# Splitting the QKV and late W1 weights into fp32r parts, with the weights of W1 as the moving operand

### What is the reference?

```python
# x: (4, 128, 512), ctx: (4, 2048, 256), all fp32
x = x + xattn(layernorm(x), ctx)          # 16 heads of 32
x = x + causal_attn(layernorm(x))         # 8 heads of 128
y = layernorm(x)
for i in range(6):                        # DEPTH
    y = attn_layer(shift_tokens(y), Wqkv[i], ...) + y
    y = ffn_layer(shift_tokens(y), ...) + y
x = x + y

def attn_layer(x, Wqkv, qs, ks, Wo):      # Wqkv: 512 x 3072, 16 heads of 64
    q, k, v = split(x @ Wqkv)
    q, k = rotary(l2norm(q) * qs), rotary(l2norm(k) * ks)
    return softmax(mask(q @ k.T * 8)) @ v @ Wo      # Wo: 1024 x 512

def ffn_layer(x, g, b, W1, b1, W2, b2):   # W1: 512 x 2730, W2: 1365 x 512
    a, gate = split(layernorm(x, g, b) @ W1 + b1)
    return a * gelu(gate) @ W2 + b2
```

### What does the change do?

The ring of slots goes from 19 to 12; the seven buffers that are freed keep the rounded part of a weight chunk. For layers 1 to 5 the six QKV chunks, and for all layers the last four chunks of W1 (`g1`, `h1`, `g2`, `h2`), are split: ScalarE copies a half chunk (128x1024) to fp32r (`high`), VectorE subtracts that from the weights (`low`), and both also split the transposed activations. Each of these products is then three fp32r matmuls (high by high, high by low, low by high) in place of an fp32 one. W1 becomes the moving operand in all its products, its biases enter by a matmul of a chosen row, GELU and the product with the gate take one instruction per chunk, and TensorE transposes the hidden rows (`turn`), which ScalarE copies into `hid`. The splitting steps are put into the lists of ScalarE and VectorE, and the order of some other steps changes. In the names `("high", a, c, h)` and `("low", a, c, h)`, `a` is 1 for the next layer, `c` is the chunk and `h` its half.

```diff
-SLOTS = 19
+SLOTS = 12
...
-ATTENTION_PE = (("product", "k0"), ("product", "q0"), ("product", "k1"), ("turn", 0), ("product", "q1"), ("scores", 0),
+ATTENTION_PE = (("product", "k0"), ("product", "q0"), ("product", "k1"), ("product", "q1", ("turn", 0)), ("scores", 0),
     ("product", "v0"), ("turn", 1), ("product", "v1", ("turn_probs", 0), ("scores", 1)), ("values", 0), ("out", 0, 0),
     ("turn_probs", 1), ("out", 0, 1, ("values", 1)), ("out", 1, 1), ("out", 1, 0))
-FFN_PE = (("gate", 0), ("value", 0), ("gate", 1), ("value", 1), ("gate", 2), ("value", 2), ("out", 0), ("out", 1), ("out", 2))
+FFN_PE = (("gate", 0), ("value", 0), ("gate", 1), ("turn", 0), ("value", 1), ("gate", 2), ("turn", 1), ("value", 2),
+    ("out", 0), ("turn", 2), ("out", 1), ("out", 2))
 ATTENTION_TURNS = ("q0", "k0", "q1", "k1", "p0a", "p0b", "m0a", "m0b", "p1a", "p1b", "m1a", "m1b")
-ATTENTION_ACT = (("rows", 0), ("rows", 1), ("rows", 2), ("keys", 0), ("rows", 3), ("exp", 0, 0), ("exp", 0, 1),
-    ("values", 0), ("keys", 1), ("probs", 0), ("exp", 1, 0), ("values", 1), ("exp", 1, 1), ("probs", 1), ("mix", 1, 0))
-ATTENTION_DVE = (("straight", 0), ("sums", 0), ("floor", 0), ("rotate", 0), ("scale", 0), ("straight", 1), ("sums", 1),
-    ("floor", 1), ("rotate", 1), ("straight", 2), ("sums", 2), ("floor", 2), ("queries", 0), ("rotate", 2), ("scale", 1),
-    ("straight", 3), ("sums", 3), ("floor", 3), ("rotate", 3), ("max", 0, 0), ("negate", 0, 0),
-    ("max", 0, 1), ("negate", 0, 1), ("invert", 0, 0), ("divide", 0, 0), ("invert", 0, 1), ("divide", 0, 1),
-    ("queries", 1), ("probs", 0), ("max", 1, 0), ("negate", 1, 0), ("max", 1, 1), ("negate", 1, 1), ("mix", 0, 0), ("mix", 0, 1),
-    ("invert", 1, 0), ("divide", 1, 0), ("invert", 1, 1), ("divide", 1, 1), ("probs", 1), ("mix", 1, 1))
-ATTENTION_POOL = (("sines", 0), ("power", 0), ("sines", 1), ("sines", 2), ("power", 2), ("power", 1), ("sines", 3),
+ATTENTION_ACT = (("rows", 0), ("rows", 1), ("rows", 2), ("keys", 0), ("rows", 3), ("high", 0, 10, 0), ("high", 0, 10, 1),
+    ("exp", 0, 0), ("exp", 0, 1), ("values", 0), ("keys", 1), ("probs", 0), ("high", 0, 11, 0), ("exp", 1, 0), ("values", 1),
+    ("exp", 1, 1), ("high", 0, 11, 1), ("probs", 1), ("mix", 1, 0), ("high", 0, 12, 0), ("high", 0, 12, 1), ("high", 0, 13, 0),
+    ("high", 0, 13, 1))
+FFN_ACT = (("x_high",), ("high", 1, 0, 0), ("gelu", 0), ("high", 1, 0, 1), ("high", 1, 1, 0), ("high", 1, 1, 1), ("high", 1, 2, 0),
+    ("gelu", 1), ("high", 1, 2, 1), ("hidden", 0), ("high", 1, 3, 0), ("high", 1, 3, 1), ("gelu", 2), ("hidden", 1),
+    ("high", 1, 4, 0), ("high", 1, 4, 1), ("hidden", 2), ("high", 1, 5, 0), ("high", 1, 5, 1))
+ATTENTION_DVE = (("straight", 0), ("sums", 0), ("floor", 0), ("rotate", 0), ("straight", 1), ("sums", 1), ("floor", 1),
+    ("scale", 0), ("rotate", 1), ("straight", 2), ("sums", 2), ("floor", 2), ("queries", 0), ("rotate", 2),
+    ("straight", 3), ("sums", 3), ("floor", 3), ("max", 0, 0), ("negate", 0, 0), ("max", 0, 1), ("negate", 0, 1),
+    ("scale", 1), ("rotate", 3), ("invert", 0, 0), ("divide", 0, 0), ("queries", 1), ("invert", 0, 1), ("divide", 0, 1),
+    ("probs", 0), ("low", 0, 10, 0), ("max", 1, 0), ("negate", 1, 0), ("max", 1, 1), ("negate", 1, 1), ("mix", 0, 0),
+    ("mix", 0, 1), ("low", 0, 10, 1), ("invert", 1, 0), ("divide", 1, 0), ("invert", 1, 1), ("divide", 1, 1), ("probs", 1),
+    ("low", 0, 11, 0), ("mix", 1, 1), ("low", 0, 11, 1))
+FFN_DVE = (("x_low",), ("low", 0, 12, 0), ("low", 0, 12, 1), ("low", 0, 13, 0), ("low", 0, 13, 1), ("hidden", 0), ("low", 1, 0, 0),
+    ("low", 1, 0, 1), ("low", 1, 1, 0), ("low", 1, 1, 1), ("hidden", 1), ("low", 1, 2, 0), ("low", 1, 2, 1), ("hidden", 2),
+    ("low", 1, 3, 0), ("low", 1, 3, 1), ("low", 1, 4, 0), ("low", 1, 4, 1), ("low", 1, 5, 0), ("low", 1, 5, 1))
+ATTENTION_POOL = (("sines", 0), ("power", 0), ("sines", 1), ("power", 1), ("sines", 2), ("power", 2), ("sines", 3),
...
+    SPANS = ((0, 512, 0), (512, 512, 0), (1023, LASTW, 1))
+    SPAN_TILES = ((0, 1, 2, 3), (4, 5, 6, 7), (8, 9, 10))
...
+    slots = [slot[1:3] for slot in ring] + [words(f"chunk{i}") for i in range(SLOTS - len(ring))]
+    by_piece = lambda t: t.rearrange("p (t n) -> p t n", t=4)
+    raw, low_part = [by_piece(slot[0]) for slot in slots], [by_piece(slot[1]) for slot in slots]
+    high_part = [by_piece(slot[0]) for slot in ring]
+    HIGHS = len(high_part)
+    W1_SPLIT = (10, 11, 12, 13)
+    def is_split(g):
+        return g % NCH in W1_SPLIT or g >= NCH and g % NCH < C_WO
+    def split_no(g):
+        return sum(is_split(k) for k in range(g))
+    def high_slot(g):
+        return high_part[split_no(g) % HIGHS]
...
+            if l:
+                for h in range(2):
+                    act.wait_ge(turned.sem, turned.at(l, turn_no[f"x{h}"] + 1))
+                    nc.scalar.copy(x_hi[:, 2 * h:2 * h + 2], bank(f"x{h}")[:, 0:256].rearrange("p (k t) -> p k t", k=2)
+                                   ).then_inc(x_high.sem, 1)
...
+            def high(ahead, c, half):
+                g = (l + ahead) * NCH + c
+                if g >= DEPTH * NCH:
+                    return
+                act.wait_ge(slot_loaded[g % SLOTS], landed(g))
+                if split_no(g) >= HIGHS:
+                    before = next(k for k in range(g) if is_split(k) and split_no(k) == split_no(g) - HIGHS)
+                    act.wait_ge(chunk_done.sem, before + 1)
+                at = (slice(None), slice(2 * half, 2 * half + 2), slice(0, width(g)))
+                nc.scalar.copy(high_slot(g)[at], raw[g % SLOTS][at]).then_inc(chunk_high.sem, 1)
...
-                for t in hidden_tiles(j):
-                    r, cols = slice(0, hidden_rows_of(t)), slice(t % 4 * P, t % 4 * P + P)
-                    ins = nc.scalar.activation(gated[r, j % 2, cols], out_of(f"g{j}")[r, cols], ACT.Gelu, bias=gate_bias(l, t))
-                ins.then_inc(gelu_done.sem, 1)
-            for j in range(3):
-                gelu(j)
+                n = SPANS[j][1]
+                nc.scalar.activation(gated[:, j % 2, 0:n], out_of(f"g{j}")[:, 0:n], ACT.Gelu).then_inc(gelu_done.sem, 1)
+            def hidden_columns(j):
+                ts = SPAN_TILES[j]
+                full = [t for t in ts if t < FT - 1]
+                src = bank(f"h{j}").rearrange("p (k t) -> p k t", k=4)
+                act.wait_ge(turned.sem, turned.at(l, turn_no[f"h{j}"] + 1))
+                ins = nc.scalar.copy(hid[:, ts[0]:ts[0] + len(full)], src[:, 0:len(full)])
+                if len(full) < len(ts):
+                    ins = nc.scalar.copy(hid[0:FTAIL, FT - 1], src[0:FTAIL, len(full)])
+                ins.then_inc(turn_read_act.sem, 1)
+            def normed_high_part():
+                act.wait_ge(turn_read_act.sem, turn_read_act.at(l, TURN_ACT.index("n0") + 1))
+                act.wait_ge(turn_read_dve.sem, turn_read_dve.at(l, TURN_DVE.index("n1") + 1))
+                nc.scalar.copy(normed_hi[:], xt[:]).then_inc(normed_high.sem, 1)
+            run(FFN_ACT, {"x_high": normed_high_part, "gelu": gelu, "hidden": hidden_columns, "high": high})
...
+            for h in range(2):
+                ks, src = slice(2 * h, 2 * h + 2), bank(f"x{h}")[:, 0:256].rearrange("p (k t) -> p k t", k=2)
+                if l:
+                    dve.wait_ge(x_high.sem, x_high.at(l - 1, h + 1))
+                    nc.vector.tensor_tensor(x_lo[:, ks], src, x_hi[:, ks].bitcast(F32), ALU.subtract).then_inc(turn_read_dve.sem, 1)
+                else:
+                    turned_copy(l, f"x{h}", xt[:, ks], src)
...
+            def low(ahead, c, half):
+                g = (l + ahead) * NCH + c
+                if g >= DEPTH * NCH:
+                    return
+                dve.wait_ge(chunk_high.sem, 2 * split_no(g) + half + 1)
+                at = (slice(None), slice(2 * half, 2 * half + 2), slice(0, width(g)))
+                nc.vector.tensor_tensor(low_part[g % SLOTS][at], raw[g % SLOTS][at], high_slot(g)[at].bitcast(F32), ALU.subtract
+                                        ).then_inc(chunk_low.sem, 1)
...
             def hidden_rows(j):
                 dve.wait_ge(gelu_done.sem, gelu_done.at(l, j + 1))
                 dve.wait_ge(chunk_done.sem, chunk_done.at(l, unit_end[f"h{j}"]))
-                for t in hidden_tiles(j):
-                    r, cols = slice(0, hidden_rows_of(t)), slice(t % 4 * P, t % 4 * P + P)
-                    ins = nc.vector.scalar_tensor_tensor(out=hid[r, t], in0=out_of(f"h{j}")[r, cols], scalar=value_bias(l, t),
-                                                         in1=gated[r, j % 2, cols], op0=ALU.add, op1=ALU.mult)
-                ins.then_inc(hidden_ready.sem, 1)
-            for j in range(3):
-                hidden_rows(j)
+                after(dve, turned, l, turn_no[f"h{j - 2}"] + 1 if j >= 2 else turn_no[f"h{j + 1}"] + 1 - NT)
+                n = SPANS[j][1]
+                nc.vector.tensor_tensor(hrow[:, j % 2, 0:n], out_of(f"h{j}")[:, 0:n], gated[:, j % 2, 0:n], ALU.mult
```

(127 more changed lines are left out.)

19 lines of the change are left out of this document (11 added, 8 removed).

### What did one profiled run look like?

The page is one execution under the profiler, slowest core; times in us unless marked ns, Lnnn a source line. Parts: engine busy times, 40 slices in busy tenths (PEclk is TensorE's granted clock), DMA queues, the critical chain, the costliest instruction groups (busy, mean ns, idle before and its releaser), DMA issues.

```text
span 679.5 us, 10451 instructions; the slowest of 8 cores (672.1 to 679.5 us)
## 1 busy us (share of the span) xinstructions
PE 630.0 (93%) x4274; PEld 458.1 (67%) x4274; DVE 296.2 (44%) x537; ACT 201.6 (30%) x489; POOL 101.8 (15%) x103
## 2 busy tenths in 40 slices
PE   7997999989889999989999899998999989998898
PEld 5664688857535797447974579645796458954687
DVE  4578766663266311663117621174211742136421
ACT  4332265522025220251202521125211351113320
POOL 1400000000052000610006100070001700024010
PEclk9999999999889988879889998897988999898998
DMA  7501052154199999945686547773477636600000
GB/s 234 153 12 52 0 156 96 65 171 140 42 308 315 306 316 317 291 119 184 207 276 211 172 136 243 245 248 127 144 246 234 243 125 192 205 17 1 1 1 8
DMA packets 65825, 111.42 MB, mean 164 GB/s; under 512 B 6130, under 2 KB 18118, under 8 KB 65780
## 3 DMA queue, kind: packets, MB, share of 16 engines
q1 hardware_dynamic: 65780, 110.77, 51.6%
HBM read 110.63 MB, written 0.13 MB: 163 GB/s over the span
## 4 chain that ended last, share of the span: by engine, by line
PE 53%; ACT 8%; DVE 6%; POOL 4%; issue 3%; ACTq 0%; POOLq 0%; DVEq 0%
PE proj L1495 22%; PE proj L1643 19%; ACT prob L1221 5%; PE score L1495 4%; POOL rnorm L1291 2%; PE proj L1483 2%; POOL turned_half L1283 2%; PE turnb L1584 1%; PE turnb L1571 1%; PE score L1562 1%; DVE prob L1384 1%; DVE qkv_rows L1328 1%; DVE rowmax L1365 1%; ACT xt L1242 1%; DVE ss L1344 1%
## 5 line engine op out<-in xcount | busy, mean ns | idle before, releaser
L1283 POOL TENSOR_TENSOR turned_half<-straight,cur_tab 128x512 f32<-128x512 f32 x24 | 37.9, 1581 | 228.0 <-ACT straight L1205 227.8
L1643 PE MATMUL proj<-xt,ring_raw 128*128 128x128 f32 (+1 forms) x568 | 69.4, 288 | 2.1 <-ACT xt L1242 2.1
L1643 PEld LDWEIGHTS proj<-xt,ring_raw 128*128 128x128 f32 (+1 forms) x568 | 68.5, 201 | 3.0 <-issue 3.0
L1430 DVE SCALAR_TENSOR_TENSOR hid<-proj,by_column,straight 128x128 f32<-128x128 f32 (+1 forms) x66 | 18.7, 344 | 116.5 <-PE proj L1643 116.5
L1495 PE MATMUL proj<-chunk,xt 128*128 128x512 f32 x120 | 61.1, 656 | 1.0 <-ACT xt L1189 0.9
L1221 ACT ACTIVATE prob<-score,negmax,rnorm 128x128 f32<-128x128 f32 x96 | 42.7, 464 | 45.1 <-DVE negmax L1373 45.1
L1643 PE MATMUL proj<-xt,ring_hi_as 128*128 128x128 f32 (+1 forms) x424 | 54.5, 298 | 0.7 <-ACT xt L1242 0.7
L1643 PEld LDWEIGHTS proj<-xt,ring_hi_as 128*128 128x128 f32 (+1 forms) x424 | 53.9, 208 | 0.9 <-issue 0.9
L1495 PE MATMUL proj<-ring_raw,xt 128*128 128x512 f32 x96 | 50.4, 669 | 1.0 <-ACT xt L1189 1.0
L1252 ACT ACTIVATE straight<-proj,by_column 128x128 f32<-128x128 f32 (+1 forms) x66 | 19.0, 367 | 91.1 <-PE proj L1643 91.1
L1291 POOL TENSOR_TENSOR rnorm<-ss,minus_half 128x8 f32<-128x8 f32 x24 | 41.8, 1753 | 12.7 <-DVE ss L1350 11.4
(11 more groups left out here) (219 smaller groups left out, 1054.4 us busy)
## 6 DMA issues: line engine op xcount, KB each, us to landing
ring_hi_as<-in_L_ffn_W_dram SPq DMA_DIRECT2D x15, 1024.0 KB, 10.2
chunk<-in_L_ffn_Wqkv_dram SPq DMA_DIRECT2D x15, 1024.0 KB, 9.0
ring_raw<-in_L_ffn_W_dram SPq DMA_DIRECT2D x15, 1024.0 KB, 6.4
ring_raw<-in_L_ffn_Wqkv_dram SPq DMA_DIRECT2D x12, 1024.0 KB, 8.3
ring_hi_as<-in_L_ffn_Wqkv_dram SPq DMA_DIRECT2D x9, 1024.0 KB, 6.4
ring_raw<-in_L_ffn_Wo_dram SPq DMA_DIRECT2D x7, 1024.0 KB, 7.4
ring_hi_as<-in_L_ffn_W_dram SPq DMA_DIRECT2D x7, 682.0 KB, 9.0
chunk<-in_L_ffn_W_dram SPq DMA_DIRECT2D x4, 1024.0 KB, 6.4
```

What stands on the lines that cost most here:

```text
L1283: nc.gpsimd.tensor_tensor(turned_half[:, r % 2].rearrange("p (h d) -> p h d", h=HALF), straight[:, r % 2].rearrange("p (h d) -> p h d", h= ...
L1430: ins = nc.vector.scalar_tensor_tensor(out=hid[r, t], in0=out_of(f"h{j}")[r, cols], scalar=value_bias(l, t), in1=gated[r, j % 2, cols], op ...
L1643: ins = nc.tensor.matmul(out_of(unit)[0:n, at:at + P], raw[g % SLOTS][:, k, at:at + n], xt[:, k], start=k == 0, stop=k == KT - 1)
```

### How fast was the old version?

| | |
|---|---|
| median of 3 runs | 677.37 us (676.62 to 677.71) |
| profiled execution | 681.29 us; its slowest core spans 679.5 us |
| busy: PE, DVE, ACT, POOL | 630.0, 296.2, 201.6, 101.8 us |
| PE busy, granted clock in 355 to 365 us (k0, q0, k1 products) | 100%, 0.85 |
| the same in 365 to 376 us (rotation and first scores) | 94%, 1.00 |
| the same in 376 to 391 us (softmax and values) | 79%, 1.00 |
| the same in 401 to 423 us (W1 products) | 100%, 0.89 |
| ScalarE exponential, 128x1024, fp32 | 1026 ns mean |
| fp32 transposes of the probabilities, four in a bank | 0.66 us |
| DMA share of its 16 engines over the span | 51.6% |

### Did it help?

Faster: a run takes 7.2% less time than it did.

| | before | with the change |
|---|---|---|
| median | 677.17 us (676.62 to 677.71) | 629.58 us (626.58 to 630.61) |
| ratio | | 0.9276 (95% interval 0.9234 to 0.9318) |
| span of the profiled core | 679.5 us | 624.8 us |
| mean granted clock, by core | 0.935 to 0.957 | 0.967 to 0.984 |
| a middle layer's attention, turned x to normed x | 46.2 us | 40.5 us |

Faster by 47.6 us, inside the range. The last two lines run from the transposes of x (`turnb L1507 x4` before, `L1630 x4` after) to the first `xt` activation of the FFN (353.92 to 400.11 and 339.16 to 379.67) and on to the next transposes (436.15 and 411.56).

A forecast was written before the change was run, and what follows sets the result against it. The prediction took TensorE, together with the serial work between its products, as the bound. From 677.4 us it took 30 for the attention and 10 for the FFN, making 637; it forecast 638 us, 8 times in 10 between 624 and 654.

The forecast's parts named there:

- The attention: Layers 1 to 5: maximum about 17.5 us after k0's start instead of 24.2, less 0.8 given back; 6 us each, 30 in all.
- The replay: New orders replayed from the start of k0 at 351.5, with split products: first negated maximum about 17.5 us later, not 24.2.
- The split work inserted later in the attention: Splitting steps placed after the first maximum in each attention were to give back some 0.8 us.
- the strongest way to the other side: Engines run in order: half of VectorE's 24.4 us per layer lands on the chain, 61 us come back, about 698 us.
- The FFN: W1 stretch in six layers: 19.7 against 21.9 us, less 0.5 for the last three transposes; 1.7 us per layer, 10 us.
- Layer 0: First layer: its QKV stays whole, so no attention gain was counted, only the FFN's 1.7 us.

### Why was the prediction right, and whose gain it had counted?

The main cause: the new attention orders of TensorE, VectorE and GpSimd. On one chip that stood near full clock (the steady chip in what follows) the kernel before took 665.0 us, the whole change 622.8 us, and the whole change with the old attention orders 662.1 us: 39.3 of the 42.2 us go when the orders go. All else of the change, the splits, W1 as the moving operand and twelve slots, is worth 2.9 us without them. It is not the orders alone either. At full clock they take some 5 us off a layer of 79.4 us by themselves (and on another chip, at like clocks, 23.6 us off the kernel, 681.2 to 657.6), and the rest of the change then takes another 3.5 us off (74.2 to 70.7). Under the old orders the same rest takes off 0.9 us (79.4 to 78.5), less than such layers differ among themselves (78.7 to 79.9, and 77.3 to 79.6). The split products and the orders need each other.

**The time (638 us, range 624 to 654; measured 629.6).** Right, and 8 us too high. Most of what was gained beyond the forecast is the FFN's: between the two profiled runs, which differ by 54.7 us on their slowest cores (679.5 and 624.8), the six FFNs with the end of the kernel gain 21.7 us where 10 were forecast, and the attention of layers 1 to 5 gains 33.4 where 30 were.

**The attention: the first maximum was to come 17.5 us after the start of k0 instead of 24.2.** The number was right: 17.6 us. The step that failed is what it was put down to. The prediction replayed the new orders and the faster products together, let the faster products open the sum, and booked the 30 us of the attention as their saving, with the orders as a mere condition: layer 0, whose QKV stays fp32 but which has the new orders too, was given nothing. In layer 0 of the steady profiles the first maximum does come 7.0 us sooner, 17.5 us after the transposes of x instead of 24.5 (4.1 us sooner on core 0 of both). In the later layers, at full clock, the maximum comes 21.7 to 22.7 us after the transposes of x in the kernel before, 17.3 us with the new orders and fp32 products, 22.1 to 23.1 us with split products and the old orders, and 15.95 us with both. The orders alone bring some 5 us, the split alone none, and the split on top of the orders 1.3 to 1.4. The replay gave the right number because it had the new orders in it. That the wrong name did no harm is luck: booked the same way, the split without the orders would have been given some 6 us per layer, and it has none.

**Why the orders matter.** In the old lists VectorE scales the keys of k0 right behind their rotation. There it waits for GpSimd's power, 20.6 us over the kernel, and holds up the cosine part of q0 and all behind it. In the new list the scaling stands behind the sums of q0, when the power is long there; no wait for a power is left in VectorE's rows. A second gain comes with it: the scaling took 1183 ns in the mean and takes 685 ns now, and the cosine part 819 and 687, as they no longer fall on GpSimd's multiplications. The Trainium skill, page "SBUF — State Buffer", section "SBUF: two separate sides", says that a VectorE instruction with two SBUF inputs and a GpSimd instruction that reads SBUF share a port pair, which the one that starts first holds alone for the whole instruction. The trace agrees nearly: with the split and the old orders a scaling that began 0.14 us behind a GpSimd product of 1.27 us took 1.69 us instead of 0.69, where the 1.13 us left of the product and 0.69 make 1.82.

**What TensorE does meanwhile.** It has to turn q0 and k0, before q1 in the old list and in the middle of q1 in the new one, and it waited for their rotation and scaling: 18.1 us in the kernel before, 23.9 us with the split and the old orders, 7.7 us with the whole change, all on the steady chip. In one of the layers 1 to 5 TensorE stands idle before these transposes for 2.71, 4.16 and 0.41 us in these three kernels, and not at all with the new orders alone. That faster products only lengthen this wait is where the split's gain went. The idle time then costs a second time: with the split and the old orders, after 4.16 us without a matmul the granted clock of the q1 product was 0.52, which is the 1.2 GHz level, and its matmuls were 0.43 us apart instead of 0.23. The Trainium skill, page "TensorE: Matmul & The Clock Gate", section "Part 1: The HAM clock gate", gives 426.7 ns for 512 columns at the lower level and 215.7 ns at the higher one; the trace agrees within 0.02 us. With the new orders the clock stays at 1.00 through this stretch. It falls a second time with the split and the old orders, in four of the layers 1 to 5 of one core: in one of them TensorE is busy for 1.87 of 4 us in the first softmax and then at 0.50 for 2 us, and in each of them the second maximum comes 9.8 us behind the first instead of 8.6. The kernel before has that in two of these layers (9.4 us instead of 8.4).

**The split work inserted later in the attention was to give back 0.8 us per layer.** It gives back 0.2 to 0.3 us: from the first to the second maximum are 7.94 us with only QKV split and 8.15 with the whole change, both at full clock, and the attention takes 39.9 and 40.2 us. The 118 us of subtractions and 101 us of copies stay off the chain in layers 1 to 5, but for this, and the strongest way to the other side, that half of VectorE's extra work lands on the chain, did not come about.

**The FFN was to gain 1.7 us per layer.** The term was mis-sized: 4.1 us in the timed layer (36.0 to 31.9). W1 with two of its three groups of transposes was put at 19.7 us and took 18.2. The matmul spacings were right (0.23 us for 512 columns, 0.16 for 343); the two chunks that stay fp32 took 3.67 and 3.44 us instead of 4 each, since the granted clock was 1.00 in this stretch and not 0.89. At full clock on both sides the FFN gains 2.1 us (32.6 to 30.5), so about half of the 4.1 is the clock: the layout with its transposes and bias rows costs about 1.0, the W1 split gives back 2.0, and the rest, about 1, is for the most part the first half of the next layer's k0, whose split products lie in this stretch (1.16 us, against 1.96 of fp32 records before).

**Layer 0.** It was to gain 1.7 us. From its own transposes of x to the next it gains 4.4 us in the first comparison (84.1 to 79.7), and on the steady chip nothing: 0.1 us gained on the cores of the layers above (81.5 to 81.3), 0.8 lost on core 0. Its FFN gains as the others do, and its first maximum comes sooner by the orders. But in the steady profile the second maximum comes 14.8 us behind the first instead of 8.4: ScalarE stands idle for 5.5 us until the first W1 chunk to be split has landed, as the rounding of that chunk stands ahead of the first exponentials in its list; the chain of waits goes back from its transfer of 10.3 us through the issues of the small bias loads (L1202). The prediction had no term for this.

**The clock.** In the first comparison the change gained 47.6 us by the medians (49.0 by the ratio), on the steady chip 42.2. On the steady chip the kernel before has W1 at 1.00, in the first comparison at 0.89. So some 5 to 7 us of the gain seem to come from the clock; no run separates them. What lifted it there stays open. With parts of the change, on another chip, the clock stood near 0.81 in the first two layers and at 1.00 in layers 3 and 4, whatever was split, but for four of the eight cores of the kernel with only W1 split, which were at 0.94 to 1.00 from layer 0 on.

Open too is which of the three lists carries most of the orders' gain; they were exchanged together.

### What carries over to other kernels?

When a change speeds up one engine and reorders the lists of the others, try the orders alone and the speed-up alone: here the first had most of the gain and the second needed it. In a list that runs in order, an instruction that needs a slow engine's result belongs behind independent work that lasts as long as that engine needs (GpSimd's turned half and power are 1.58 and 1.75 us in the mean, 3.3 us per part here), and not behind the instruction that its data comes from. A wait on TensorE can cost more than itself: after the one of 4.16 us here the next 3.2 us ran at a granted clock of 0.52.

### What did the runs show of the hardware that was not expected?

- Within one kernel and one core the granted clock can differ by layer: with the new orders only, core 0 had W1 at 0.81 in layer 0 and at 1.00 in layer 2; between transposes of x, layer 0 took 86.3 us (186.93 to 273.25) and a layer at 1.00 takes 74.2. What ends the lower clock while the same work goes on is not shown. The two rows, W1 products of both layers, have the same products and almost the same busy share:

```profile
235.00:256.00 21.00, 20.66 (x155) 20.69 (x156) 2.49 (x9) 3.87 (x11) 0.00 (x0) 0.81 0.95 290
402.00:423.00 21.00, 20.79 (x182) 20.69 (x183) 3.52 (x13) 5.78 (x14) 0.00 (x0) 1.00 0.67 198
```

- The kernel before took 677.2 us in the first comparison, 694.9 us on the chip of the partial kernels and 665.0 us in the last, and the ratio of the change moved from 0.9276 to 0.9366.
- An fp32 product of 512 columns took 0.86 us at full clock (3.44 us for four), and three fp32r ones 0.69 us: the split saves a fifth of TensorE's time, and that is time saved only where nothing else holds the engine up.
